# One load in place of four for a group's packed rows, and a new sequence of steps on all engines

### Which function is being tuned?

```python
GROUPS = [list(range(25)), [0, 1, 2, 3, 4, 5, 6, 7, 8], [0, 9, 10, 11, 12, 13, 14],
          [6, 7, 8, 12, 13, 14], [3, 4, 5, 9, 10, 11]]
def _graph_conv(x, adj, W, b):
    A = adj + jnp.eye(n, dtype=adj.dtype)
    deg = jnp.sum(A, axis=-1)
    deg_safe = jnp.where(deg == 0, 1.0, deg)
    dinv = jnp.where(deg == 0, 0.0, deg_safe ** (-0.5))
    norm_adj = dinv[:, :, None] * A * dinv[:, None, :]
    support = jnp.einsum('bnd,de->bne', x, W)
    out = jnp.einsum('bnm,bme->bne', norm_adj, support) + b
    return jax.nn.relu(out)
for g, idx_list in enumerate(GROUPS):
    h = _graph_conv(x[:, idx, :], adj[:, idx][:, :, idx], W1[g], b1[g])
    out_g = _graph_conv(h, adj_g, W2[g], b2[g])
    fused = fused.at[:, idx, :].add(norm_w[g] * out_g)
...
x = _layernorm(x + L0_gnn(x, adj))     # the layer above
x = _layernorm(x + L1_gnn(x, adj))     # attention, 8 heads, log(adj) added to the scores
x = _layernorm(x + L2_gnn(x, adj))     # normalised graph convolution
x = _layernorm(x + L3_gnn(x, adj))     # five gated (GRU) steps
```

### Which lines change?

`load_packed_x` and `load_packed_adj` issue one transfer per group whose source spans the four graphs; before it was one per graph. The two waits that count them go from 16 x 8 to 16 x 2 a pass. All four `MERGE` strings of letters are replaced by others with the same letters for each stretch of passes; what a step computes is the same.

```diff
 MERGE = dict(
-    tensor=(("ABBBBABBBBBBBAABBAABAAABAABAABABAABABAABABABABAAAABABAABAABATAATAAARARRIAZZBABTAABTARBRARIAZZBABATBBTAARRRABBA"
+    tensor=(("BAABBABBBBBBBAABBBAABAABAABAABBAAABBAAABABABABAAAABABABAAABATAATAARAARARIAZZBAATBATBRABRRAIAZZBBATBBATARRARBATI"
...
-    vector=(("CCBBBBCBBBBBCBMMMMBPPBPPBCBBMMBMMBPPPPCAAAAACMMMMPRPPPBMMMMPCCPPRPCARAAACBABRCBRRMMMMRRPBBPPRCRPCCRBRMBMMBRRSM"
+    vector=(("CBBCBCBBBBCBBBMMMMPPBPPCBBBBMMBMBMPPPPCRAAAAAMMMMCPPPPBMMMMPCPCPRPCAAARACBRASBCRRMMMMBRRBPPRBPCRCPBCRBRMMBRRMM"
...
-            ("RBCSMRBRMSMBMBRRPSCRCSPRPPSBSRCSRBBSMRRMSBRSMPMRSSPPPSRSSASAAARCSRASRRCSSMRMMSPMSRRPPSPRSRBMRMSSMRMPSSCSRRCSPP"
+            ("BRCBSMRRMBBSMMRRBSCRSCPPRPSPSCRSRBMSBRRMSMSBMRPPSSRPPSSRSASRASAACARRSRCSSMRMMSMSPRPRSPPSRRBRMSSMMMPRSSCSRRCSPP"
...
         def load_packed_x(eng, g, it):
             b0 = it * (NG * GB) + g * GB
-            for b in range(GB):
-                eng.dma_start(xs[g][NS * b:NS * b + NS, :], x[b0 + b, 0:NS, :]).then_inc(xs_in, 16)
+            eng.dma_start(xs[g][:, :], x[b0:b0 + GB, 0:NS, :]).then_inc(xs_in, 16)
 
         def load_packed_adj(eng, g, it):
             b0 = it * (NG * GB) + g * GB
-            for b in range(GB):
-                eng.dma_start(adjc[NS * b:NS * b + NS, g, :], adj[b0 + b, 0:NS, 0:NS]).then_inc(small_in, 16)
+            eng.dma_start(adjc[:, g, :], adj[b0:b0 + GB, 0:NS, 0:NS]).then_inc(small_in, 16)
...
                 if kind == "l0_deg":
-                    dve.wait_ge(small_in, (it + 1) * (16 * PAIR))
+                    dve.wait_ge(small_in, (it + 1) * (16 * NG))
...
-                    pe.wait_ge(xs_in, (it + 1) * (16 * PAIR))
+                    pe.wait_ge(xs_in, (it + 1) * (16 * NG))
```

More of the change, by code:

```diff
@@ L69 @@
-    vector=(("CCBBBBCBBBBBCBMMMMBPPBPPBCBBMMBMMBPPPPCAAAAACMMMMPRPPPBMMMMPCCPPRPCARAAACBABRCBRRMMMMRRPBBPPRCRPCCRBRMBMMBRRSM"
[L70 to L75, removed]
-            ("RBCSMRBRMSMBMBRRPSCRCSPRPPSBSRCSRBBSMRRMSBRSMPMRSSPPPSRSSASAAARCSRASRRCSSMRMMSPMSRRPPSPRSRBMRMSSMRMPSSCSRRCSPP"
[L77 to L94, removed]
+    tensor=(("BAABBABBBBBBBAABBBAABAABAABAABBAAABBAAABABABABAAAABABABAAABATAATARAARARIAZZBAATBATBRABRRAIAZZBBATBBATARRARBATI"
+             "BAAZBATAARZARRTAIZZTABRRBRTAIZTBZARRARITABATZZBRRRATBIATZZARRARTBAAIZATZATAARARTARBIATZZARRBATARITZZRABRRTIATZ"
+             "ZBRRBARIATBZAZTRBBRATRAIBAABZTZABATARBRRATIAZTZRABRRAITABAZZTARRARTIZBATZBRRRTIABZTAZBRRATRAAAZITZATAARARARTIB"
+             "ZTZARRBARTAIZTBZRABRARTAIZTZRBRRABTIAZZTABRBARTABRAABIATZZAATBARRTABRITZAZARRABRTIZAZBTRARRTIABZTZBRRTRITAZZAA"
+             "BRATRABRAATIAAZZ"),
+            ("TARARTRATIZZABRRABRITABAZZBTRARRTAIZTZRBRRBIATAZZTBBARRARTABBAAIBAZTAATZARRTRATIBZAAZRRABRTIBZATZRARTARITBZAZB"
+             "RRATRIAZTZRRARTBAIAAZBZTAA"),
+            ("TARATRARITBZZRRBRTIBZAATZARARRBATIATZZRRRBTIAZZABTRABBATRARIAABZZATBAATRBATBRRTIAZZBRRRAITAAZZATBARRTARITBZAZB"
+             "RRTBARITZZARRARTAZAABITZAAATARTRATRIBZZRRARATBIZATZABRRRBTIATZZARRRTIABZTAZARBRABRTABZAABBIAZTAATBRARTARTIBZAZ"
+             "BARRRTIBZTAZARRRATIABTZZBRRTRABAIZATZARRTABRAAIATAZTRZRARATIAZTZRBARRATABIZABTZBRRRTIAZTAZBRRRAITBAAZZTRBBRART"
+             "ABBAIAZBATBZAATRARRTIATZBZRRBRITAZAATAZRARTRATIZZBARRRATBIZATZRRATBARBAAZAITATAZRATRARIBAZTZABRRARTIBAZZTRBART"
+             "ARITZZARRRTAIZTAAZRRRTAZIAAZATAATARRTRIATZZRRRATIBZTAZARRARTAIATZZBRRTARAIZTAZARRTARIAAZATZATRRTRITZZRRRBTIZTZ"
+             "BRRRTIZTZRRRTIZZTRRTIRTTZZRRRTITZZRRRTIZZTRRRTIZTZRRRTIZTZRRRIZZTTTRRRIZZTTRRRIZZT")),
@@ new lines @@
+    vector=(("CBBCBCBBBBCBBBMMMMPPBPPCBBBBMMBMBMPPPPCRAAAAAMMMMCPPPPBMMMMPCPCPRPCAAARACBRASBCRRMMMMBRRBPPRBPCRCPBCRBRMMBRRMM"
+             "SRPSPRPCPRAAAARASRCRSMRSMMPRMSSRSRPSRPRPSBRSMMRMSSCRSRPPMSRPRCPRRSRCAAAARRSCASRSCBMSMRRMMSPBRBRPBPRSPSCRSBSBCR"
+             "SRMBMSCRMRBSMSRPPPRSSPSSSARAASRASCSRARSRSMMMRSPMSPRRSPPSRCRMSBSRMMPRSMSCRSRPCPSRRPRRRSCARAAASRCABRSCSMMRSRMBMS"
+             "BPRBRBPSBRPSCRPCSSCRSRMBSMRBRMMSSRPPPRSSPSSSAAASARCRSASRRCRMMMSSPRMSSPRSRPPSRRBSSRMMMMRSSCSRRPCSPRRPPRRRRCARAA"
+             "ASSCASS"),
+            ("BRCBBSRMMRSBMBPRBRMPSCSRPPCRSSCRSRBMSMBRMRSSRPMPRPSSPSSAASSAARRSCARSRCRSMMSMRMPSSRSRPPPSRRBRMSSMMMPRSSCRSRPPSC"
+             "RRPSRSAARRAACSSRRCA"),
+            ("BRCBSMRRMBBSMMRRBSCRSCPPRPSPSCRSRBMSBRRMSMSBMRPPSSRPPSSRSASRASAACARRSRCSSMRMMSMSPRPRSPPSRRBRMSSMMMPRSSCSRRCSPP"
+             "RRPSRRRACSRAAACRSABRSCSMMRRMBBSMBRRPPSBRSCRSPSPBRSCRCSRMRBMSRMSMPBRPPSSPRSSSSAAAACSRARRSRMMSSMMPRSSCRSRPPSPRRS"
+             "BRSMMMRMSSCCRSRPPPSRRPRRSRRAAAARBSCARCCSSBRBSRMBMMBSRBRMPPSBRSCRSSPPRSCRCSMRMRMBSMSPRPRSPSPSRSSSRAASAACARSRCRS"
+             "SMMRMMSSRRSPPPPSRRRSMMSBMRMSSPPRSRCSRCRPPRRSAARAARCSRCASRSCSMMRRMMPSRRPCSSRPPCSRSCSMRRMSMRRMPSRSCPRPSSPRSSSSAA"
+             "AASRASRRCRSSMMRSSMRSRPMPSPRRPSRSMMRMMSSCRSRPPPSRRPRRRSRAAAASRASRSCSRRSRRSRSRSSRSRSRRSSRCSRSSSRRSSSSRSRSSRRSSRR"
+             "SRSRSSRSRSRSSRSSSSSSSSSSSSSSSS")),
@@ new lines @@
+    scalar=(("BBBBBBDAAMMMDMAMMMMBBAABAABBMMMMBACMCMMMDRARARARARMRMCMRCRMDRARRMBMRMRMBSRABSARASRASRMSSRMBRMSBMSRRSBRASCRMSCR"
+             "MSMRSRMDSARRASRASRARSMMSRCRMSMRCRSSADRSRSMRMSMRSBRSMBRASBSARSRSASARBSMRSMRMBMSRRSASBMRSCRSCRMSMDRSRMSARRARSASR"
+             "ARSMRSCRMSMMRCRDSSARSRSRMMSMRBSMRSBARSASBRRASSASRMBMRSMSRMSBRRSBASRSCMRSCRSMSRMRMSDARRASRS"),
+            ("ARARSSMRRMCMSCMRDSRSARSSRRMSMBMRSRSMBRABSARSASSRASRMMSRMSBRBMSRSRBASRMRSCMSCRMSMRSRSDASRSARR"),
+            ("ARASRMSRCMRSCRMDMRSSRASRSRSMRMSSMBRMRABSRASRBASSARBSRSMSMRMBMSRSRBASRMRSCMSCRSDMSRRMSARSSARARRASRSMMRMRCSMRCSR"
+             "SDRSARSRSMRMMRSSMBRABSBASARRSSARSMMRBSMSBRMSRSRSBARSCRMSCMRSMMRSRSDARARRRSSRAASRMSRMCMSMRCSDRSRSASRRMSMMRBSMRS"
+             "BRABSASRRASSASBRRSBMSRMMSMRSRBASRMSRSCMRMSCRSRMSDARASRRASRASRMMRCSRMCSMRDSSRARSMSRRMSMRMSRSRASARSASSRASRSRSMRM"
+             "SMRSMRSRACSRMSCMRSMMRSRSARSARSRRRSSRRSCRSRSRSCRSRSRSSRRSSSRRSRSRSRSRSRSRRSSRSRSRSSSSSSSSSSSSSS")),
@@ new lines @@
+    gpsimd=(("BDDBDAADAAACCDDRBARCARRDRCDRRARSRAASRSRSRSCRASRCSRDSRDRSACARSBRSRSRSRSDCRSRADSSRASRASRSRSCRSRCSRSDRADRSABRCASR"
+             "SRSDRASRDSRSCSRSARSACARSRSRSSRRSCRDSRDSRA"),
+            ("BRCSARSRSDRSRSCRSRADSRSASCRASRSRSRSRSRSCDARSDRA"),
+            ("BRCSRSARSDRSRSCRSDARSRSASCARSRSRSRSRSARSDCRDSRABARCSRSRSRSRDSRSRACDSSRSARASRSRCSSRRSARDCSRRDASBRCASRSRSRSARSRS"
+             "CDDRSSRAAASRSRCSRSRSRSRSCRDDRSACARSRSRSDARSDRCSRSRSRSASCARSRSRSRSRSCRSARSRARCSRSRSRSRSRSCRSRSSRSRSRSRRSSRSSSSS"
```

### What did one profiled run look like?

How to read it: one execution, slowest core, us unless ns; L and a number is a source line. 1 busy time by engine, 2 the same in 40 slices (tenths; PEclk the granted TensorE clock), 3 DMA queues, 4 the chain that set the end, 5 groups by cost and what they waited for, 6 DMA issues and landing times.

```text
span 1663.4 us, 34267 instructions
## 1 busy us (share of the span) xinstructions
PE 1575.9 (95%) x12166; PEld 1263.8 (76%) x12166; DVE 1423.2 (86%) x3696; ACT 1235.1 (74%) x3015; POOL 872.9 (52%) x1006
## 2 busy tenths in 40 slices
PE   8789999999999999999999999999999999999987
PEld 7667787787878778787877878788787877877766
DVE  5687989989898898989989898998979889798776
ACT  3567778786877778787877878787787776877655
POOL 3144655545565555555555455654556545465542
PEclk9999999999999999999999999999999999999999
DMA  3010101001010000101000010101001000000000
GB/s 95 20 43 1 31 27 30 14 14 43 14 30 27 18 27 14 43 14 30 25 20 26 14 33 24 30 14 29 28 14 30 27 18 26 14 27 14 14 0 20
DMA packets 84801, 40.88 MB, mean 25 GB/s; under 512 B 10757, under 2 KB 84634, under 8 KB 84634
## 3 DMA queue, kind: packets, MB, share of 16 engines
q1 hardware_dynamic: 84058, 38.56, 8.4%
q10 hardware_dynamic: 576, 0.15, 0.0%
HBM read 30.29 MB, written 8.39 MB: 23 GB/s over the span
## 4 chain that ended last, share of the span: by engine, by line
PE 60%; DVE 23%; ACT 8%; POOL 4%; issue 4%; SPq 1%; DMA 0%; POOLq 0%; DVEq 0%; ACTq 0%
PE RA L1092 14%; PE RB L1092 13%; PE Q L1052 6%; PE RT L1052 4%; DVE stats L786 3%; PE Q L1203 3%; PE Q L1220 2%; DVE tr L958 2%; DVE un L953 2%; ACT e_s L704 2%; PE M L1131 2%; DVE s_ng L892 2%; DVE p_s L901 1%; ACT nn L744 1%; PE RT L1286 1%
## 5 line engine op out<-in xcount | busy, mean ns | idle before, releaser
L704 ACT ACTIVATE e_s<-Q,s_ng 128x128 f32<-128x128 f32 x1024 | 291.7, 392 | 27.1 <-DVE s_ng L892 26.9
L622 POOL TENSOR_TENSOR h_lo<-hT,h_hi 128x512 fp32r<-128x512 f32 (+1 forms) x163 | 204.8, 1257 | 155.8 <-ACT h_hi L730 127.0
L630 POOL TENSOR_TENSOR hd<-hT,nn 128x512 f32<-128x512 f32 x156 | 201.5, 1292 | 134.7 <-ACT nn L744 134.1
L626 POOL TENSOR_SCALAR un<-tr 128x512 f32<-128x512 f32 (+1 forms) x164 | 104.1, 635 | 294.7 <-ACT tr L740 294.6
L744 ACT ACTIVATE nn<-tr,wT 128x512 f32<-128x512 f32 (+1 forms) x164 | 118.0, 722 | 81.9 <-DVE tr L958 80.6
L892 DVE TENSOR_REDUCE s_ng<-Q 128x4 f32<-128x512 f32 x256 | 168.6, 681 | 8.7 <-PE Q L1203 8.4
L901 DVE TENSOR_TENSOR p_s<-Q,adjTe 128x512 f32<-128x512 f32 x256 | 169.4, 683 | 5.5 <-PE Q L1052 4.6
L740 ACT ACTIVATE tr<-RA,b_rz 128x512 f32<-128x512 f32 (+1 forms) x160 | 111.0, 694 | 73.2 <-PE RA L1092 71.9
L1052 PE MATMUL Q<-ident,e_s 128*128 128x128 f32 x1024 | 153.0, 277 | 7.3 <-ACT e_s L704 7.2
L1092 PE MATMUL RA<-agg_hi,comp_hi 128*128 128x512 f32 (+1 forms) x320 | 145.7, 455 | 11.0 <-DVE agg_lo L943 10.2
L1052 PEld LDWEIGHTS Q<-ident,e_s 128*128 128x128 f32 x1024 | 123.8, 143 | 35.8 <-ACT e_s L704 15.1
(11 more groups left out here) (245 smaller groups left out, 4419.5 us busy)
## 6 DMA issues: line engine op xcount, KB each, us to landing
adjn<-in_adj_dram SPq DMA_DIRECT2D x32, 256.0 KB, 3.0
xin<-in_x_dram SPq DMA_DIRECT2D x32, 256.0 KB, 3.4
adjr<-in_adj_dram SPq DMA_DIRECT2D x32, 256.0 KB, 3.1
out_dram<-x SPq DMA_DIRECT2D x32, 256.0 KB, 2.4
adjc<-in_adj_dram SPq DMA_DIRECT2D x124, 4.0 KB, 2.1
xs<-in_x_dram SPq DMA_DIRECT2D x120, 16.0 KB, 1.8
W1s<-in_L_gnn_W_dram SPq DMA_DIRECT2D x1, 640.0 KB, 4.7
W2s<-in_L_gnn_W_dram SPq DMA_DIRECT2D x2, 320.0 KB, 5.0
```

Of the source, the lines that this page charges most:

```text
L622: pool.tensor_tensor(h_lo[g][:, c], hT[g][:, c], h_hi[g][:, c], ALU.subtract).then_inc(SG["h_lo"][g], 1)
L630: pool.tensor_tensor(hd[g][:, c], hT[g][:, c], nn[g][:, c], ALU.subtract).then_inc(SG["hd"][g], 1)
L704: ins = act.activation(e_s[:, j, c, :], Q[j][:, c * P:(c + 1) * P], ACT.Exp, bias=s_ng[:, j, c:c + 1])
```

### How fast was the old version?

| | before |
|---|---|
| median of 3 runs | 1662.55 us |
| profiled execution: its own time | 1665.81 us |
| its span | 1663.4 us |
| PE busy | 1575.9 us, 95% |
| DVE busy | 1423.2 us, 86% |
| ACT busy | 1235.1 us, 74% |
| POOL busy | 872.9 us, 52% |
| chain that ended last, by engine | PE 60%, DVE 23%, ACT 8%, POOL 4% |
| packed `adjc` loads | 124 on SyncE's queue, 4 KB each, 2.1 us to landing |
| packed `xs` loads | 120 on SyncE's queue, 16 KB each, 1.8 us to landing |
| mean granted TensorE clock | 0.99 |

### What happened to the run time?

Run time stayed within half a per cent, down by 0.29%.

| | before | after |
|---|---|---|
| median | 1662.49 us (10 runs, 1658.2 to 1666.01) | 1656.82 us (10 runs, 1655.7 to 1658.48) |
| ratio to before | | 0.9971, 95% interval 0.9963 to 0.9979 |
| profiled execution: its own time | 1665.81 us | 1655.95 us |
| its span | 1663.4 us | 1654.2 us |
| chain that ended last | PE 60%, DVE 23% | PE 68%, DVE 16% |

The two profiled executions lie 9.2 us apart in span, the medians 5.7 us. So a term read from this one pair of traces may be a few us too large, and the timed ratios have the last word.

A forecast was written before the change was run, and what follows sets the result against it. The prediction took TensorE to bound the kernel, busy 194.21 of 200 us in a steady stretch. Its sum was 1662.5 - 4.1 (late stall) - 1 (early wait) - 1.5 (new sequence) = 1656 us, range 1648 to 1664 us.

The forecast's parts named there:

- Loads, at the last pass: At the write of a_i, placed in pass 13: VectorE's 4.10 us stand for adjc counted as gone, -4.1 us.
- Loads, no stall left: Same place: last adjc issued near 1364.2, landing 2.1 us later near 1366.3, before VectorE asks at 1366.7.
- Loads, the early wait of 2.4 us: In an early pass, where TensorE has slack: one more wait for adjc shortened, counted as -1 us.
- The start of the kernel: At the very start: nothing won, as GpSimd takes up deg_z at 6.14 us without idle time before it.
- The new sequence, -1.5 us: Middle of the run: new order takes a little of some 35 us idle TensorE; a guess, several us either way.
- The prediction's rival: In 16 passes: steps ahead of what they wait for, 0.4 us more each, about 1666 us; slower by over 0.2%: 0.14.

### Why was the prediction right in its time and wrong in its parts?

**The main cause of the gain is the loads, and it was shown.** With one load per group and the old order of steps the kernel took 1654.86 us, 0.9956 of before (0.9940 to 0.9971); with the new order and the old loads 1662.66 us, 1.0008 (0.9999 to 1.0017). Sixteen issues stood one behind another on SyncE's queue, so VectorE's first reader of adjc (its write of a_i) in the last pass waited 4.10 us for the last adjc and TensorE 4.18 us for the agg_lo behind it; with four issues these are 0.59 and 0.66 us.

**Loads, at the last pass: the mechanism was right, a term was missing.** The prediction counted -4.1 us, the whole wait. With the loads alone the stretch from VectorE's write of a_i in pass 13 to the end fell from 489.8 to 483.5 us, so -6.3 in the traces. The wait gives 3.5 us of it (4.18 - 0.66). Another 1.6 us is TensorE's clock, which the prediction left out: behind the wait it was granted 0.50 (1.2 GHz) from 1374 to 1380 us, and with the loads alone 1.00 (2.4 GHz) throughout; the same few steps took 7.73 us and then 6.09 us. A last 1.0 us arises late in the kernel, where the traced execution of before ran at a granted clock of 0.57 from 1568 to 1572 us and the other did not; that this hangs on the loads isn't shown. In the changed kernel TensorE waited 1.28 us there, and the clock fell to 0.50 behind it all the same, for some 3 us. The prediction placed the stall in pass 13; it was pass 15.

**Loads, no stall left: wrong.** The prediction expected the last adjc at 1366.3, in time before VectorE asked. VectorE still waited 0.59 us with the loads alone and 0.96 us in the changed kernel. The issues went nearly as reckoned: the last adjc came 1.18 us behind the first, where 1.35 had been put in as three issues of 0.45 (only two lie between them, and they took 0.59 each). But the landing took 1365.07 - 1361.98 = 3.1 us with the loads alone and 1362.77 - 1359.33 = 3.4 us in the changed kernel, where 2.1 us, the median of the quarter-size loads of before, had been put in.

**Loads, the early wait of 2.4 us: right.** It is gone with the loads alone, and the write of a_i that it had held up comes 1.2 us earlier (95.28 us for 96.47), where -1 us had been counted. By pass 5 the lead in the traces is 2.5 us (388.2 for 390.7); the other 1.3 us arises just before it, where the clock of the traced execution of before was granted 0.50 from 384 to 387 us and the other's was not. Together the loads were put at -5.1 us and measured at -7.3 us (-4.8 to -10.0), so the timed runs don't exclude the forecast size.

**The start of the kernel: right.** The prediction saw no gain in an earlier adjc there, and there was none: a_i is written at 3.41 us and no longer at 4.15 us, but the a_i of the next pass comes at 36.67 us, where it came at 36.50 us.

**The new sequence, -1.5 us: this is the step that failed.** It was a guess with no row behind it, and what was reckoned as one small term is several large ones of opposite sign. In the changed kernel the strings of passes 5 to 12 cost time: with the strings of before put back for these passes alone, the kernel took 1646.14 us, 0.9907 of before (0.9892 to 0.9921), some 10 us less than the changed kernel's 1656.82 us, and one of these passes took 97.8 us again and not 98.8. The strings of the last passes, added to the loads, gave 4.3 us (1654.86 to 1650.59 us), and those of the first passes on top of that 4.4 us (to 1646.14 us); the intervals of these three kernels touch or overlap (0.9940 to 0.9971, 0.9914 to 0.9944, 0.9892 to 0.9921), so the two sizes are rough. The sum of the three, -4.3 - 4.4 + 10.7, is +2 us, and with the old loads the new strings measured 1.0008 (0.9999 to 1.0017): no gain, where 1.5 us had been forecast. That the forecast of 1656 us met 1656.82 us is luck in part, two misses that cancel: the loads gave 2 us more than counted, the sequence 3 to 4 us less.

**Why the body lost.** TensorE's waits between 500 and 1180 us, inside the body, rose from 18.8 to 28.6 us with the same work done, most of it near the end of a pass: for the third layer norm's x from ScalarE 7.7 to 10.0 us, for x1 (the first layer norm's) from VectorE 3.2 to 6.5, for h_rem 1.2 to 4.5. That the strings cause this is shown by putting them back. The clock is not the cause: with the old strings of these passes in the changed kernel it fell to 0.50 three times in them, as in the changed kernel itself, and they took 782.8 us; with one step of VectorE moved it fell once, and they took 791.9. Which pair of steps in the strings does it is open. Moving one update of VectorE back behind the x1 normalise took x1's longest wait from 1.3 to 0.8 us and gave it to h_rem, for no measurable gain; putting back VectorE's string without the other three cost 41 us. The prediction's rival, a new order that puts a step ahead of what it waits for and so loses a little in each pass, was right for these passes. It had been given 0.4 us a pass; it was 1.0 us in the traces.

The 1666 us that this rival was given did not come, because it held in 8 of 16 passes only and the passes before and behind these gained.

### What carries over to other kernels?

Look for the one place where an in-order engine waits for a transfer queued behind others, and count issues on that queue, not bytes: some 7 us of 1662 came from 61 issues on that queue in place of 244, in a kernel whose main engine was 95% busy and whose DMA engines stood idle nine tenths of the time. When a change brings a new order of steps for several stretches, time each stretch by a step that occurs once a pass, and look at the granted clock in each: here two gained and one lost, and the sum hid a kernel 10 us faster. Treat the orders of several engines as one object: with one engine's string of four put back, the kernel was 41 us slower than with all four new, and with all four put back 10 us faster.

### What did the runs show of the hardware that was not expected?

TensorE's clock adds to the price of a stall. In the last pass of before the granted clock went from 1.00 to 0.50 behind a wait of 4.18 us and stayed there from 1374 to 1380 us; a matmul of 0.39 us took 0.63 us, and the steps behind the wait took 1.6 us more than in the kernel with the loads alone, where the clock stayed at 1.00. The time of one and the same kernel goes with its mean granted clock: of seventeen runs of before, the four with a clock of 0.988 or 0.989 took 1663.8 to 1664.8 us, the four with 0.992 or more 1657.3 to 1659.7 us.

A load of four times the rows took longer to land. With the loads alone and in the changed kernel the last adjc took 3.1 and 3.4 us from its issue to VectorE's start, in the other kernels with whole loads 3.4 to 3.8 us; the median of a quarter-size load was 2.1 us on the page. In the last pass its issue took 0.53 and 0.57 us with the loads alone (0.78 us once in the changed kernel), where the median of a quarter load was 0.42 us. Four quarter loads thus take 1.81 us to issue and one whole load 0.53 us. Part of the longer landing may be traffic: two loads of 256 KB are issued on the same queue just ahead of the packed ones, and the last whole adjc follows them by 2 us, the last quarter load by some 7. At the start of the kernel, where no such load is ahead, VectorE began 2.7 us after the issue of the whole loads and some 2.0 us after that of the last quarter load.

The packets fell by 84801 - 80960 = 3841, those under 512 B by 3840, while the bytes stayed (40.88 and 40.85 MB). There are 256 packed loads before (124 + 120 on SyncE's queue, 12 on ScalarE's) and 64 after. The one packet left over is on an instruction queue (69 and 68).

The Trainium skill, "DMA: Bandwidth & Descriptors", section "Why a DMA increments its semaphore by 16 and not by 1", says that a load is spread over the largest number of DMA engines up to 16 that divides the slowest dimension longer than 1 of both its sides, and that each engine taking part writes one completion. By that rule the old loads (32 rows) use 16 engines and the new ones (4 graphs outermost in the source) only 4, and the completions are 256 x 16 - 64 x 4 = 3840 fewer: the trace agrees to the packet. Four engines in place of sixteen for the whole load may also be why it lands later; no run tried that by itself.
